# A long-convolution block with an expert MLP on eight cores: new order of the work, forward matrices summed by transfers, an fp32 output projection, GpSimd's products moved

**Trace summary.** How to read it: one execution, slowest core, us unless ns; L and a number is a source line. 1 busy time by engine, 2 the same in 40 slices (tenths; PEclk the granted TensorE clock), 3 DMA queues, 4 the chain that set the end, 5 groups by cost and what they waited for, 6 DMA issues and landing times.

```text
span 425.0 us, 5915 instructions; the slowest of 8 cores (413.7 to 425.0 us)
## 1 busy us (share of the span) xinstructions
PE 393.5 (93%) x1880; PEld 217.5 (51%) x1880; DVE 330.2 (78%) x498; ACT 166.0 (39%) x203; POOL 89.6 (21%) x49
## 2 busy tenths in 40 slices
PE   1379998799999999999999799999999999999995
PEld 0334456644787658685833365444445444444441
DVE  3784799999804986999999688888878666666667
ACT  2585605324331323172453346666661222222220
POOL 0000002200401954610002860555550000000000
PEclk9999999788888888888878989999999999999999
DMA  7997000000000000220373511333100020000002
GB/s 190 328 285 241 0 0 2 0 0 2 0 0 2 0 2 0 76 74 0 100 202 81 149 51 50 99 101 100 50 0 2 2 99 2 0 1 2 0 2 99
DMA packets 15016, 25.44 MB, mean 60 GB/s; under 512 B 1797, under 2 KB 6021, under 8 KB 14986
## 3 DMA queue, kind: packets, MB, share of 16 engines
q1 hardware_dynamic: 14690, 24.94, 19.4%
q10 hardware_dynamic: 296, 0.12, 0.1%
HBM read 22.96 MB, written 2.10 MB: 59 GB/s over the span
## 4 chain that ended last, share of the span: by engine, by line
PE 76%; DVE 11%; issue 6%; DMA 3%; ACT 2%; SPq 1%; POOL 1%; DVEq 0%; ACTq 0%; POOLq 0%
PE ps L340 19%; PE ps L341 19%; PE ps L342 19%; PE ps L428 12%; DMA inw_f<-in_in_w 3%; DVE xres L1335 1%; PE ps L403 1%; DVE acc_v L979 1%; PE ps L569 1%; SPq L285 1%; DVE ks L987 1%; PE ps L548 1%; PE ps L353 1%; POOL vx L1398 1%; PE ps L549 1%
## 5 line engine op out<-in xcount | busy, mean ns | idle before, releaser
L1335 DVE SCALAR_TENSOR_TENSOR xres<-ps,pick,xres 128x512 f32<-128x512 f32 x128 | 86.8, 742 | 0.0
L428 PE MATMUL ps<-z,fwd 128*128 128x256 f32 x256 | 66.1, 426 | 1.9 <-ACT spec_k L738 1.9
L428 PEld LDWEIGHTS ps<-z,fwd 128*128 128x128 f32 x256 | 55.0, 216 | 12.5 <-issue 3.3
L864 ACT ACTIVATE relu<-ps,b 128x512 f32<-128x512 f32 x32 | 22.0, 687 | 89.2 <-PE ps L342 89.2
L1321 DVE TENSOR_TENSOR hid_lo<-relu,hid_hi 128x512 f16<-128x512 f32 x32 | 24.7, 772 | 41.0 <-ACT hid_hi L867 40.8
L1414 POOL TENSOR_TENSOR w_lo<-wst,w_hi 128x1024 f16<-128x1024 f32 x16 | 36.0, 2257 | 83.0 <-DVE yconv L1188 49.0
L340 PE MATMUL ps<-ht_hi,w_hi 128*128 128x512 f16 (+1 forms) x136 | 49.8, 366 | 0.2 <-DVE ht_lo L1285 0.2
L342 PE MATMUL ps<-ht_hi,w_lo 128*128 128x512 f16 (+1 forms) x136 | 49.8, 366 | 0.0
L341 PE MATMUL ps<-ht_lo,w_hi 128*128 128x512 f16 (+1 forms) x136 | 49.8, 366 | 0.0
L340 PE MATMUL ps<-w_hi,hid_hi 128*128 128x512 f16 x128 | 48.5, 379 | 0.6 <-DVE xres L1335 0.6
L342 PE MATMUL ps<-w_hi,hid_lo 128*128 128x512 f16 x128 | 48.5, 379 | 0.0
(11 more groups left out here) (193 smaller groups left out, 658.6 us busy)
## 6 DMA issues: line engine op xcount, KB each, us to landing
wst<-in_w1t SPq DMA_DIRECT2D x8, 512.0 KB, 4.6
wst<-in_w2t SPq DMA_DIRECT2D x8, 512.0 KB, 4.2
inw_f<-in_in_w SPq DMA_DIRECT2D x3, 1024.0 KB, 13.0
x_sb<-in_x SPq DMA_DIRECT2D x8, 256.0 KB, 7.3
decay<-in_decay SPq DMA_DIRECT2D x1, 2048.0 KB, 24.8
xres<-in_x SPq DMA_DIRECT2D x8, 256.0 KB, 6.3
out<-xres SPq DMA_DIRECT2D x8, 256.0 KB, 2.3
ow<-in_out_w SPq DMA_DIRECT2D x1, 1024.0 KB, 7.1
```

The source lines that it names most:

```text
L428: last = mm(o, fwd[:, at, :], z[tr % 2][:, pos, src, :], start=src == 0, stop=src == 1)
L864: fn(relu[n % 2][:, :], bank(B_HID[n % 3]), ACT.Relu, bias=b1[:, n % NE:n % NE + 1]).then_inc(h_r, 1)
L1335: stt(x1, bank(B_ACC + t), pick[m][:, t * NE + e:t * NE + e + 1], x1, ALU.mult, ALU.add).then_inc(o_d, 1)
```

**Timings so far.**

| what | before |
|---|---|
| median of 3 runs | 431.75 us |
| lowest, highest | 426.79, 440.23 us |
| profiled execution, its span | 425.0 us |
| spans of the eight cores | 413.7 to 425.0 us |
| TensorE matmul busy | 393.5 us, 93% |
| VectorE busy | 330.2 us, 78% |
| ScalarE busy | 166.0 us, 39% |
| GpSimd busy | 89.6 us, 21% |

**Computes.**

```python
def layer(x):                                # x: 8 x 1024 x 512, one batch entry for each core
    u = layernorm(x)
    up = u @ in_w + in_b                     # 512 -> 1536
    uc = causal_depthwise_conv3(up) + short_b
    x0, x1, v = split(uc)                    # 512 channels each
    h = sin(freq*(z @ w1 + b1)); h = sin(freq*(h @ w2 + b2)); h = sin(freq*(h @ w3 + b3))
    k = ((h @ wo) * decay).T                 # a filter of 1024 taps for every channel
    vx = v * x1
    y = irfft(rfft(vx, 2048) * rfft(k, 2048))[:1024] + vx * filt_bias
    x = x + (y * x0).T @ out_w + out_b
    f = layernorm(x)
    idx = top_k(softmax(f @ router_w.T + router_b), 4)      # 4 of 16 blocks for each token
    hid = relu(f @ w1.T + b1), kept in the chosen blocks    # 2048
    return x + hid @ w2.T + b2
```

**Change tried.** The order of the program on every engine is new. All eight projection steps of `v` and `x1` come ahead of the first forward transform, and the last step (11) comes behind all inverse transforms. The forward matrices are no longer built by TensorE: GpSimd issues eight transfers, four that write the high parts as fp32 and four that add the low parts in place, each waited for. The output projection multiplies the fp32 gates by the fp32 weights. The four products `vx` and four of the eight `combine` are on VectorE, the other `combine` stay on GpSimd beside `multiply`. The square roots go from ScalarE to a power on GpSimd. Two of the MLP's weight pieces get their low parts on VectorE. The first two projection steps are both of `v` (8, 9 in place of 8, 4).

```diff
-ORDER = (8, 4, 9, 5, 10, 6, 11, 7, 0, 1, 2, 3)
+ORDER = (8, 9, 4, 5, 10, 6, 11, 7, 0, 1, 2, 3)
...
         @block.gpsimd
+            def load_forward():
+                for n, (rows, mats) in enumerate(FWD_CUTS):
+                    g_.dma_start(fwd[rows, mats, :], a["fwd_hi"][rows, mats, :]).then_inc(fwd_in, 16)
+                    pool.wait_ge(fwd_in, 16 * (n + 1))
+                for n, (rows, mats) in enumerate(FWD_CUTS):
+                    g_.dma_start(fwd[rows, mats, :], a["fwd_lo"][rows, mats, :], accum_op=ALU.add).then_inc(fwd_in, 16)
+                    pool.wait_ge(fwd_in, 16 * (len(FWD_CUTS) + n + 1))
...
-            for g in range(NG):
-                product(g)
-            for i in range(2 * NPAIR):
+            for i in range(2):
+                power_x(i)
+            load_forward()
+            for i in (0, 1):
+                combine(i)
+            pool.wait_ge(y_l, 4)
+            for i in (4, 5):
                 combine(i)
...
         @block.tensor
-            def merge(b):
-                (28 matmuls of up to 512 columns in 7 banks; ScalarE copied them into fwd)
...
-            project(2)
-            pe.wait_ge(k_tap, NT)
-            project(3)
-            for n in range(NPAIR):
-                forward(n)
+            project(3)
+            for j in TAPS[4:]:
+                taps(j)
+            for s in range(4, 8):
+                project(s)
+            for p in range(NPAIR):
+                forward("k", 0, p)
             for r in range(2):
                 transpose_vx(0, r)
...
-            for n in range(3 * NPAIR, 4 * NPAIR):
-                forward(n)
             project(10)
-            for i in range(4):
+            for p in range(NPAIR):
+                forward("x", 1, p)
+            for i in range(4 * NHALF):
                 inverse(i)
             project(11)
-            for i in range(4, 8):
-                inverse(i)
...
-                mm(bank(OP_BANK[n]), high, ow_hi[:, g, :], start=False, stop=False)
-                mm(bank(OP_BANK[n]), high, ow_lo[:, g, :], start=False, stop=False)
...
-                last = mm(bank(OP_BANK[n]), g_lo[h][:, gi, n * P:(n + 1) * P], ow_hi[:, g, :],
-                          start=False, stop=g == NG - 1)
+                last = mm(bank(OP_BANK[n]), gates[h][:, gi, n * P:(n + 1) * P], ow[:, g, :], start=False, stop=g == NG - 1)
...
         @block.vector
-            for h in range(NHALF):
-                inverse_butterfly(h)
-                for g in range(GH * h, GH * h + GH):
-                    gate(g)
-                if h == 0:
-                    short_conv(11)
-                for g in range(GH * h, GH * h + GH):
-                    low_gate(g)
+            inverse_butterfly(0)
+            for g in range(GH):
+                gate(g)
+            inverse_butterfly(1)
+            for g in range(GH, NG):
+                short_conv(8 + g)
+                gate(g)
```

More of the change, by code:

```diff
@@ L39 @@
 NMAT = 4 + 3 * (NPOS - 1)
+FWD_CUTS = tuple((rows, mats) for mats in (slice(0, 16), slice(16, NMAT)) for rows in (slice(0, 64), slice(64, P)))
 C1, C2, C3 = (float(np.cos(np.pi * k / 8)) for k in (1, 2, 3))
@@ L215, in build, with up_of, pair_bank, block_bank @@
         NDI = 21
-        NMB, THIRDS = 7, (2, 1, 0)
-        DVE_X, ACT_X, HALF = (0, 2), (1, 3, 4, 5, 6, 7), NT // 2
-        X_BANK = (2, 3, 4, 5, 0, 1, 7, 0)
+        DVE_X, ACT_X, HALF = (1, 3, 4, 6), (0, 2, 5, 7), NT // 2
+        X_BANK = (0, 1, 7, 3, 5, 0, 1, 7)
+        TAPS = (0, 4, 1, 5, 2, 6, 3, 7)
         TAP_BANK = (0, 1, 7, 6)
         def prod(i):
[L224 to L236, removed]
+            return prods[i % 4]
+        def up_of(s):
+            return up_x0[s - NJ + NG] if s >= NJ - NG else up[s % 2]
+        def pair_bank(use):
+            return (0, 6)[PAIR_USES.index(use) % 2]
+        def block_bank(use):
+            return (2, 4)[BLOCK_USES.index(use) % 2]
+        def done_of(kind, uses, use):
+            return sum(u[0] == kind for u in uses[:uses.index(use) + 1])
+        def wait_pair_free(eng, use):
+            at = PAIR_USES.index(use) - 2
+            if at < 0:
+                eng.wait_ge(k_tap, NT)
+                return
+            kind = PAIR_USES[at][0]
+            eng.wait_ge({"k": k_ev, "t": xs_ev, "x": pt_d}[kind], done_of(kind, PAIR_USES, PAIR_USES[at]))
+        def wait_block_free(eng, use):
+            at = BLOCK_USES.index(use) - 2
+            if at < 0:
+                return
+            kind = BLOCK_USES[at][0]
+            eng.wait_ge({"p": up_ev, "i": iv_ev}[kind], done_of(kind, BLOCK_USES, BLOCK_USES[at]))
+        def transform_at(kind, h):
+            return NPAIR * TRANSFORMS.index((kind, h))
+        def butterfly_at(kind, h):
+            return ND * BUTTERFLIES.index((kind, h))
         def piece_parts(i):
@@ L405, in transpose_vx, with forward @@
                 last.then_inc(vx_t, 1)
-            def forward(n):
-                tr, p = divmod(n, NPAIR)
-                if n == 0:
-                    pe.wait_ge(k_tap, NT)
[L412 to L421, removed]
+            def forward(kind, h, p):
+                wait_pair_free(pe, (kind, h, p))
+                pe.wait_ge(bf_d, butterfly_at(kind, h) + READY[p])
+                if (kind, h, p) == ("k", 0, 0):
+                    pe.wait_ge(fwd_in, 16 * 2 * len(FWD_CUTS))
+                    pe.wait_ge(fwd_set, 3)
                 for i in range(2):
@@ L454, in inverse, with project_half @@
                 last.then_inc(iv_mm, 1)
-            def merge(b):
[L458 to L469, removed]
-                    to = o[:, 0:(rows.stop - rows.start) * P]
-                    for i in range(2):
-                        last = mm(to, ident16[:, :], hl[:, i, rows, :].rearrange("p a n -> p (a n)"), start=i == 0, stop=i == 1)
-                last.then_inc(mg_mm, 1)
-            def first_part(s):
-                pe.wait_ge(inw_l, s + 1)
+            def project_half(s, c):
+                g = ORDER[s] % NG
+                pe.wait_ge(inw_l[2], g // 2 + 1)
                 for k in range(KD):
-                    project_part(s, k, range(1))
+                    project_part(s, k, range(c, c + 1))
             pe.wait_ge(zt_in, 16)
@@ L484, in _ @@
                 transpose_x(t)
+            pe.wait_ge(inw_l[2], 1)
+            pe.wait_ge(xt_l, HALF)
+            project_half(0, 0)
+            for k in range(2):
+                project_part(1, k, range(1))
+            for t in range(HALF, NT):
+                transpose_x(t)
+            for k in range(2, KD):
+                project_part(1, k, range(1))
             pe.wait_ge(fw_in, 16)
             filter_layer(1)
-            pe.wait_ge(xt_l, HALF)
-            first_part(0)
-            for t in range(HALF, NT):
-                transpose_x(t)
@@ L506, in _ @@
+            project_half(0, 1)
+            project_half(1, 1)
+            filter_layer(2)
+            pe.wait_ge(inw_l[1], 1)
+            project(2)
             pe.wait_ge(f_sin, 3)
-            pe.wait_ge(mg_ev, NMB)
-            for j in range(NT):
+            pe.wait_ge(f_ev, 3)
+            for j in TAPS[:4]:
                 taps(j)
-            project(2)
-            pe.wait_ge(k_tap, NT)
             project(3)
-            for n in range(NPAIR):
-                forward(n)
+            for j in TAPS[4:]:
+                taps(j)
@@ L515, in _ @@
+            for s in range(4, 8):
+                project(s)
+            for p in range(NPAIR):
+                forward("k", 0, p)
             for r in range(2):
                 transpose_vx(0, r)
-            for s in range(4, 8):
+            pe.wait_ge(inw_l[0], 1)
+            for s in (8, 9):
                 project(s)
-            for n in range(NPAIR, 2 * NPAIR):
-                forward(n)
+            for p in range(2):
+                forward("k", 1, p)
             for r in range(2):
@@ L522, in _ @@
                 transpose_vx(1, r)
-            for n in range(2 * NPAIR, 2 * NPAIR + 2):
-                forward(n)
-            pe.wait_ge(inw_l, 3)
-            project(8)
-            for n in range(2 * NPAIR + 2, 3 * NPAIR):
-                forward(n)
-            project(9)
-            for n in range(3 * NPAIR, 4 * NPAIR):
-                forward(n)
+            for p in range(2, NPAIR):
+                forward("k", 1, p)
+            for p in range(NPAIR):
+                forward("x", 0, p)
@@ L659, in _ @@
             route(0)
-            for n in range(AHEAD):
-                mlp_in(n, 2)
             for n in range(NB):
@@ L787, in _ @@
-            root(slice(HALF, NT), tables["meanvar"], tables["std"], ag_d, sd_d)
+            split_inw(2, 0, 2)
+            norm_x(0)
+            norm_x(2)
             for t in range(HALF):
                 split_x(t)
+            norm_x(5)
+            norm_x(7)
             sine(0)
-            split_inw(1)
+            for t in range(HALF, NT):
+                split_x(t)
             take_layer(1)
```

(192 more changed lines are left out.)

527 lines of the change are left out of this document (237 added, 290 removed).

**Predicted.** The prediction took TensorE, busy 93% of the span, as the bound and summed TensorE work removed plus gaps closed: about 12 us off the profiled 425 us, 413, and 415 us with the spread of runs, range 405 to 427 us.

**Effect.** The kernel now needs 7.0% less time.

The changed kernel took 397.4, 397.7, 417.0, 417.8 and 417.9 us in five runs, the kernel before 426.6 to 440.2 us in the same comparison. The ratio is 0.9305, with a 95% interval of 0.9273 to 0.9337: faster. The ratio sets the two fast runs of 397.4 and 397.7 us, in which no core spent a long stretch at a granted clock of 0.81, against runs of before of about 427 us, and in the profiled execution of before six cores had that clock for some 150 us. In the comparisons of the experiments the kernel before also ran without such cores, six times, at 416.3 to 417.1 us. Against their median of 416.5 us, 397.6 us is a ratio of 0.955 (an estimate, since the two were not measured side by side). So by this estimate the program is worth 19 us, and the rest is the clock of whole pairs of cores.

A forecast was written before the change was run, and what follows sets the result against it.

The forecast's parts named there:

- The output projection as 7 us less of TensorE's work: Output projection: 96 fp16 matmuls, about 25 us, become 32 fp32 ones, about 17 us; 7 us less if nothing waits.
- Merges 3 us: Building of the forward matrices on TensorE: the merges that go were claimed to be worth 3 us.
- closed gap 3.5 us: Stretch from 60 to 80 us: TensorE no longer waits while VectorE makes the first butterfly, claimed to give 3.5 us.
- start 1 us: Start of the kernel, where part of TensorE's idle time lies: claimed that it may give 1 us.
- TensorE does not wait at 60 to 80 us: First butterfly on VectorE: four more projection steps keep TensorE at work meanwhile, claimed to give 3.5 us.
- The MLP 10 to 13 us earlier: Tail: no high or low parts follow VectorE's last gate, so the MLP should begin some 10 to 13 us earlier.
- Products and sums on VectorE, some 10 us where TensorE is waited for: Products and sums on VectorE cost some 10 us there, mostly in stretches where TensorE is the one waited for.
- The strongest rival: First forward transform waits some 20 us for eight GpSimd transfers ending at 100 us or later: about 436 us; slower 0.09.

**Why the prediction was wrong.**

The forecast was 415 us: 12 us off the profiled 425 us, and 2 us added for the spread of the runs. On full-clock cores (those that spent no long stretch at a granted clock of 0.81) the change took 19 us off (413.7 to 415.3 us before, 394.2 to 395.9 us after), and in the measured ratio, 0.9305, 30 us. The direction was right. Two steps failed: the output projection was priced with the wrong sign, and the waits and lost clock around TensorE's later stages were put at nothing. The two errors partly hid each other.

**The main cause of the gain** is that TensorE is kept at work where it used to wait for VectorE, ScalarE or GpSimd, and so keeps its full clock. On a full-clock core it was not busy for 41.9 us before and for 29.4 us after, 12.5 us less. Its busy time fell by 5.3 us (371.8 to 366.5 us), although its work did not shrink: the fp32 output projection adds 7 us and the merges and taps take 6 us off, so by estimate 6 to 7 us of busy time are clock that it no longer loses. Three pieces were tried by themselves:
- Projection steps 8 and 9 fill the time of VectorE's second butterfly. With them and their short convolutions put back among the later forward transforms, TensorE waits 9.0 us for the butterfly, the granted clock of that stretch is 0.74, two later waits of 4.4 and 1.5 us open, and the kernel takes 413 us in place of 397.5 us.
- The last projection step fills the time before the gates. Put back between the inverse transforms, it leaves a wait of 1.7 us, and 33 of 48 core spans were some 11 us longer, with a granted clock of 0.52 (half is 1.2 GHz) in the fp32 output projection that follows. 24 useless matmuls in front of that output projection removed the wait and brought all 32 core spans to 395 to 397 us.
- The fp32 output projection, alone on the kernel before, took the full-clock cores from 409 to 416 us to 403 to 408 us. The wait of 5.1 us for a high part and VectorE's low parts of 1.7 us each go, and the clock of 0.86 in that stage became 1.00.

**The output projection as 7 us less of TensorE's work: wrong in sign.** The forecast took a row of 64 fp32 records in 16.80 us as 64 matmuls of 0.26 us. They were 32 matmuls, each two records, on a core at the 0.81 clock. An fp32 matmul of 512 columns takes TensorE 0.87 us at the full clock, and three fp16 ones 0.65 us: 28 us in place of 20.7 us, 7 us more. That the part alone still made the full-clock cores 8.5 us faster, close to the 7 us forecast, is luck: it paid off by the waits and the clock that the sum had not priced. The Trainium skill's page FP8 and Floating Point Precision (TensorE Precision Notes) counts four passes of the array for true fp32; by these starts (0.87 us against 0.216 us) the trace agrees.

**Merges 3 us, closed gap 3.5 us, start 1 us: right in kind, too small.** Eight projection steps and the taps were done at 75.2 us; before, they would have been at 81.2 us: 6 us, of which the merges are 3.3 us and the taps 2.4 us (6.4 us before, twice 2.0 us after), as their new order puts neighbours on different halves of the rows. The forecast had no term for that. The stage with the gap, the first filter half and the first transposes, went from 22.5 to 16.15 us, 6.3 us in place of 3.5 us; waits of 1.9 and 2.9 us went. The merges, the taps and the start were not run by themselves.

**"TensorE does not wait at 60 to 80 us" held, but the order alone was not the reason for the gain.** With the same order alone on the kernel before, that gap closed and a wait of 9.8 us opened 30 us later, and the full-clock cores took 418 to 422 us, 7 us more than before.

**The MLP 10 to 13 us earlier: mis-sized.** The second product of the first MLP step came at 227.3 us against 247.5 us on a full-clock core of before, 20 us earlier (and 31.5 us earlier than at 258.9 us on the core of 425.0 us from which the forecast started). The rest then gives 2.4 us back, in the first MLP steps, where the second half's layernorm now stands.

**The clock was left out.** The page before showed a granted clock of 0.8 from 75 to 240 us, and the forecast took it as given and the same after. There are two things in it. The short falls to half clock follow the waits of TensorE, and the change removes nearly all of them: on core 1 of before they last 20.5 us in five stretches, on core 7 of after there is none before the end. The long stretches at 0.81 come to pairs of cores; they cost a core 10 us before (424 against 414 us) and 20 us after (415.5 against 395 us). In the comparisons of the experiments they came to eight of the 14 runs of the kernel before; they came to three of five runs of the changed kernel, to two of four with all sums on GpSimd, to two of five with steps 8 and 9 late, to all six with the fp32 output projection alone on the kernel before, and to none of the 14 runs of the other three variants (the new order alone on the kernel before, and the last step between the inverse transforms without and with filler). What decides that was not found. So 11 of the 30 us of the ratio are the clock of pairs, and whether the change moved their odds is open.

**Products and sums on VectorE, some 10 us where TensorE is waited for: half tested, and held.** With all sums back on GpSimd the time was the same (397.3 us): VectorE's low parts went from 1.22 to 1.76 us each beside them, 4.4 us in all, against 5.4 us of sums that it no longer had. The four products were not moved back. The Trainium skill's page SBUF — State Buffer (Who interferes with whom) says that a tensor_tensor with both inputs in SBUF contends with GpSimd's reads; these times agree.

**The strongest rival, that the first forward transform waits for the eight serial transfers, was close.** The last of them landed at 73.0 us, and the first forward matmul that needs them began at 75.2 us, without a wait. Had the first forward transform stayed at 60.5 us, TensorE would have waited about 12 us for them, by estimate; that was not run.

**What to carry to other kernels.**

Where TensorE sets the pace, look at the granted clock of a core in each stage before pricing a change, and ask of each wait of TensorE what comes behind it: a wait of 1.7 us in front of an fp32 stage cost most cores 11 us here, and work moved into it, even useless work, paid. Count the matmuls of the program against the records of the trace before taking a price from a row. Compare cores of the same clock: here 11 of the 30 us between whole runs were clock.

**What the runs showed of the hardware.**

- With the last projection step put back between the inverse transforms, cores that ran the same program in the same execution either kept the full clock or were at half clock through the fp32 output projection (0.52 granted for 18 us, TensorE busy 18.00 of 18.00 us). Six of the eight cores stayed there for 20 to 24 us. Being busy with fp32 matmuls did not bring the clock back at once. In the fp16 output projection of the kernel before, core 1 fell to half clock behind a wait of 1.4 us as well, at 201.6 us, and had the full clock again at 205.0 us.
- Fp32 matmuls that use 64 of the 128 rows ran side by side when neighbours were on different halves: their records start 0.01 us apart in pairs, and eight records took 1.99 us, where 16 in the old order took 6.40 us.
- A granted clock of 0.81 fell on pairs of neighbouring cores (2 and 3 at 424 and 425 us beside 0 and 1 at 415.3 and 413.7 us in the profiled execution of before). The Trainium skill's page TensorE: Matmul & The Clock Gate (Part 1) describes a peak-current limiter at 13/16 that takes a whole die once three of its cores run dense matmuls. The level agrees; the extent does not, since two cores of a die kept the full clock beside two that did not, and the MLP, some 165 us of fp16 matmuls on all eight cores, ran at 1.00 in the profiled executions of before and after.
- Eight transfers that write fp16 tables as fp32 and add to them in place, waited for one by one on GpSimd, took from 22.9 us to 73.0 us for 3.3 MB of written data, beside the loads of the start.
